# A fused cross-attention, self-attention and FFN kernel: scores of the next pair at the end of a step, key factors in turns, skewed transfers from ScalarE's queue, half of the FFN beside the last tile

**Profile.** How to read it: one execution, slowest core, us unless ns; L and a number is a source line. 1 busy time by engine, 2 the same in 40 slices (tenths; PEclk the granted TensorE clock), 3 DMA queues, 4 the chain that set the end, 5 groups by cost and what they waited for, 6 DMA issues and landing times.

```text
span 762.5 us, 11198 instructions
## 1 busy us (share of the span) xinstructions
PE 585.5 (77%) x4533; PEld 352.1 (46%) x4533; DVE 352.5 (46%) x789; ACT 184.3 (24%) x428; POOL 206.3 (27%) x152
## 2 busy tenths in 40 slices
PE   4895858559974995599579748974997825999997
PEld 2742436336543643464455335643645512444443
DVE  5821532471275128324821580185135053996534
ACT  0221114121413331241124122413331210222121
POOL 0232324130504131332315030504101005993000
PEclk9797979968995998599779968995998965999999
DMA  8909808924770674079227904770360300440101
GB/s 334 394 14 390 361 17 295 309 64 178 261 233 14 257 235 179 14 301 283 88 91 275 317 16 168 248 241 15 111 194 0 85 1 28 165 139 1 56 1 55
DMA packets 41619, 122.49 MB, mean 161 GB/s; under 512 B 19544, under 2 KB 21336, under 8 KB 36704
## 3 DMA queue, kind: packets, MB, share of 16 engines
q1 hardware_dynamic: 41568, 121.78, 45.7%
HBM read 111.28 MB, written 10.49 MB: 160 GB/s over the span
## 4 chain that ended last, share of the span: by engine, by line
PE 41%; DVE 22%; DMA 20%; POOL 7%; issue 5%; ACT 3%; SPq 1%; DVEq 0%; POOLq 0%
DVE area L1030 10%; DMA skew<-area 7%; PE s_ps L964 7%; PE w_ps L951 7%; PE s_ps L710 7%; DMA area<-in_kt_dram 6%; PE w_ps L725 5%; DMA area<-skew 5%; PE w_ps L689 5%; POOL area L397 5%; PE u_ps L798 3%; PE s_ps L662 2%; ACT area L529 1%; PE w_ps L822 1%; DVE area L1102 1%
## 5 line engine op out<-in xcount | busy, mean ns | idle before, releaser
L1030 DVE BATCH_NORM_STATS2 area<-area 128x6 f32<-128x384 f32 (+1 forms) x208 | 98.9, 544 | 6.1 <-DMA area<-in_nat_dram 6.1
L1071 DVE CUSTOM_DVE_ANT_0 area<-s_ps,area 128x512 f32<-128x512 f32 (+1 forms) x32 | 17.8, 574 | 150.0 <-PE s_ps L710 150.0
L798 PE MATMUL u_ps<-area 128*64 128x384 f32 (+1 forms) x416 | 74.1, 501 | 11.5 <-ACT area L492 11.5
L710 PE MATMUL s_ps<-area 128*64 128x512 f32 (+1 forms) x384 | 69.4, 511 | 6.8 <-DMA area<-in_kt_dram 6.8
L403 POOL TENSOR_TENSOR area<-area 128x512 f32<-128x512 f32 (+1 forms) x24 | 31.0, 1322 | 155.9 <-ACT area L483 155.9
L689 PE MATMUL w_ps<-area 128*64 128x128 f32 x384 | 38.1, 386 | 39.8 <-POOL area L397 39.8
L951 PE MATMUL w_ps<-area 128*128 128x512 f16 x256 | 62.0, 387 | 6.5 <-DVE area L1201 6.5
L725 PE MATMUL w_ps<-area 128*128 128x128 f32 x512 | 63.1, 283 | 0.0
L725 PEld LDWEIGHTS w_ps<-area 128*128 128x128 f32 x512 | 60.2, 197 | 6.2 <-issue 5.7
L397 POOL TENSOR_TENSOR area<-area 128x16 f32<-128x16 f32 (+1 forms) x16 | 39.2, 2447 | 87.7 <-DVE area L1045 87.7
L408 POOL TENSOR_TENSOR area<-area 128x1 f32<-128x1 f32 x16 | 8.8, 547 | 196.0 <-DVE area L1141 196.0
(11 more groups left out here) (153 smaller groups left out, 864.5 us busy)
## 6 DMA issues: line engine op xcount, KB each, us to landing
area<-in_nat_dram SPq DMA_DIRECT2D x48, 768.0 KB, 8.5
area<-in_kt_dram SPq DMA_DIRECT2D x24, 1536.0 KB, 7.2
area<-in_wf_dram SPq DMA_DIRECT2D x32, 256.0 KB, 8.2
skew<-area SPq DMA_DIRECT2D x8, 1024.0 KB, 8.0
area<-in_wf_dram SPq DMA_DIRECT2D x16, 512.0 KB, 3.4
area<-in_aw_dram SPq DMA_DIRECT2D x4, 1024.0 KB, 11.9
area<-skew SPq DMA_DIRECT2D x16, 256.0 KB, 5.0
area<-in_x_dram SPq DMA_DIRECT2D x8, 256.0 KB, 7.4
```

The lines of the kernel that those rows point to most:

```text
L710: ins = pe.matmul(S[ch][u * L:(u + 1) * L, 0:n], a_sb[:, c, u * L:(u + 1) * L], x[:, u, c, :], start=(c == 0), stop=(c == KC - 1))
L798: ins = pe.matmul(U[u * L:(u + 1) * L, 0:DC], pT[g % 2][0:m, i, u * L:(u + 1) * L], nat[0:m, j, u, :], start=(j == 0), stop=(j == NJ - 1))
L1030: dve.bn_stats(st[b][0:m, 2 * j + u, :], nat[0:m, j, u, :]).then_inc(s["key_stats"], 1)
```

**Old kernel.**

| | us |
|---|---|
| median of 3 runs (range) | 765.09 (761.77 to 765.3) |
| profiled execution, its own time | 764.4 |
| its span | 762.5 |
| 0 to 104.6: start-up and step 0 | 104.6 |
| 104.6 to 530.7: steps 1 to 6 | 426.1 (71.0 each) |
| 530.7 to 649.0: steps 7 to 9, first weight blocks | 118.3 |
| 649.0 to 762.5: FFN and last stores | 113.5 |

**Computes.**

```
x = x + xattn(layernorm(x), ctx)   # one head, queries 64, keys 1601, both layer-normed again, softmax, Wo
x = x + attn(layernorm(x))         # 16 heads of 32, length 64, scores + q . rel_emb[i - j], softmax
x = x + ffn(layernorm(x))          # 512 -> 2048 -> 512, exact gelu, weights rounded to -1, 0, 1 by their mean magnitude
```

**Patch.**

**Scores.** Step n now makes the scores of pair n+1, in the order chunk 0, chunk 1, tail, chunk 2, spread over the end of the step; `scores_out` (ScalarE) copies them into `sc`, and `scale_scores` multiplies `sc` by the factors in PSUM. **Factors.** `spread_factors` (ScalarE) copies each factor over 64 columns, and `key_factors` transposes these 13 tiles; `rb` and `p_scale` are gone. The second multiplication is done by VectorE while it copies the transposed tile out of PSUM (`pt_scale` in place of `pt_out`). **Offsets.** The query's part of the score offset is a row sum: `key_offsets` on GpSimd and `key_offset_sums` on ScalarE. One of the two normalising passes over `x` goes (its epsilon is put into the variance). **Skew.** ScalarE issues the store and the loads. The addition of the skewed scores (`radd`) and the scaling of the probabilities (`probs_scale`) move from VectorE to GpSimd. **Start.** The product `xwvo` moves from ahead of step 0 into it, and is centred afterwards. **End.** There are 8 steps. The rest of tile 7's attention follows, partly between blocks of the FFN, whose first half needs tiles 0 to 3 alone; `hidden` has two PSUM banks in place of three, and 8 weight blocks are made ahead in place of 3. **SyncE.** Its order in a step is: the `nat` groups, with weight pieces in between, then `load_x`, `load_kt(n+1, 2)`, and chunks 0, tail and 1 of pair n+2.

The core of the diff, without blank lines; of the `step` functions the removed lines, and the parts for n == 0, are left out:

```diff
+                pool.wait_ge(s["x_turned"], t + 1)
+                pool.tensor_tensor(y, y, wrow, ALU.mult).then_inc(s["cq_terms"], 1)
...
+            def radd(t):
+                pool.wait_ge(s["clip_done"], t + 1)
+                pool.wait_ge(s["skew_loaded"], 32 * (t + 1))
+                pool.tensor_tensor(ssb, ssb, rsk, ALU.add).then_inc(s["radd_done"], 1)
+            def probs_scale(t):
+                pool.wait_ge(s["row_scale_step"], 5 * (t + 1))
+                pool.tensor_tensor(psb, psb, rows16[:, 4, :].unsqueeze(2).to_broadcast([P, H, L]), ALU.mult).then_inc(s["probs_ready"], 1)
...
+                else:
+                    for f in range(3):
+                        neg(f)
+                if t is not None:
+                    radd(t)
+                if r is not None:
+                    row_rstd(r, "ln2_var", "ln2_rstd", VE2, RS2)
+                    add_fb2(r)
+                if more:
+                    rstd(p + 1, 0)
+                    key_offsets(p + 1)
+                else:
+                    neg(3)
+                    neg(4)
+                if t is not None:
+                    probs_scale(t)
+                if more:
+                    rstd(p + 1, 1)
+                row_rstd(p, "ln1_var", "ln1_rstd", VE1, RS1)
+                add_abo(p)
...
+            neg(5)
+            neg(6)
+            row_rstd(LAST_T - 1, "ln2_var", "ln2_rstd", VE2, RS2)
+            add_fb2(LAST_T - 1)
+            neg(7)
+            radd(LAST_T)
+            for f in range(AHEAD, AHEAD + EXP_AFTER + 1):
+                neg(f)
+            probs_scale(LAST_T)
+            for f in range(AHEAD + EXP_AFTER + 1, KF):
+                neg(f)
+            row_rstd(LAST_T, "ln2_var", "ln2_rstd", VE2, RS2)
+            add_fb2(LAST_T)
...
+            def key_offset_sums(t):
+                act.wait_ge(s["cq_terms"], t + 1)
+                at_least(act, s["cq_done"], t)
+                act.activation(y, y, ACT.Identity, bias=0.0, scale=1.0, accum_out=sm(CQR)).then_inc(s["cq_sum"], 1)
+                act.wait_ge(s["cq_sum"], t + 1)
+                act.activation(sm(CQ + t), sm(CQR), ACT.Identity, bias=sm(CC), scale=1.0).then_inc(s["cq_done"], 1)
+            def spread_factors(p, g):
+                n, m = group(g)
+                act.wait_ge(s["rs_ready"], 2 * p + (1 if g < 2 else 2))
+                at_least(act, s["rb_ps"], 4 * p)
+                act.copy(spread[0:m, 4 * g:4 * g + n, :].rearrange("p n (u q) -> p (n u) q", u=2),
+                         rs[p % 2][0:m, 8 * g:8 * g + 2 * n].unsqueeze(2).to_broadcast([m, 2 * n, L])).then_inc(s["factors_spread"], 1)
+            def scores_out(p, ch):
+                n = CW if ch < NCH else TAIL
+                act.wait_ge(s["chunk_scored"], 4 * p + PLACE[ch] + 1)
+                act.copy(sc[:, chunk(ch)], S[ch][:, 0:n]).then_inc(s["scores_taken"], 1)
...
+                exps(p)
...
                 if t is not None:
                     q_out(t)
                     k_out(t)
+                    g_out(t)
+                    skew_store(t)
                 if r is not None:
                     ctx_out(r)
+                for i in wms[0:2]:
+                    magnitude(i)
                 if t is not None:
+                    skew_load(t)
+                context_scale(p)
+                if more:
+                    yTx_out(p + 1)
...
+                for i in wms[2:3]:
+                    magnitude(i)
+                cT_out(p)
+                if more:
+                    a_out(p + 1)
+                    key_offset_sums(p + 1)
                 if t is not None:
                     row_exp(t)
+                if more:
+                    scores_out(p + 1, 0)
+                for i in wms[3:4]:
+                    magnitude(i)
                 if r is not None:
                     z_out(r)
+                if more:
+                    spread_factors(p + 1, 0)
+                    spread_factors(p + 1, 1)
+                    scores_out(p + 1, ORDER[1])
+                    scores_out(p + 1, ORDER[2])
+                yT_out(p)
                 if t is not None:
                     probs_out(t)
+                if more:
+                    scores_out(p + 1, ORDER[3])
+                    spread_factors(p + 1, 2)
+                    spread_factors(p + 1, 3)
+                for i in wms[4:6]:
                     magnitude(i)
+            for n in range(NT):
                 step(n)
+            q_out(LAST_T)
+            k_out(LAST_T)
+            g_out(LAST_T)
+            skew_store(LAST_T)
+            ctx_out(LAST_T - 1)
+            skew_load(LAST_T)
...
                     for i in range(n):
-                        j = 4 * g + i
-                        for u in range(2):
-                            dst = W[g][u * L:(u + 1) * L, i * P:(i + 1) * P] if g < 3 else U[u * L:(u + 1) * L, DC:DC + TAIL]
-                            one = rs[p % 2][0:m, 2 * j + u:2 * j + u + 1].to_broadcast([m, L])
-                            ins = pe.matmul(dst, one, ident_f[0:m, 0:m], start=True, stop=True)
+                        dst = W[g][:, i * P:(i + 1) * P] if g < 3 else S[3][:, 0:TAIL]
+                        ins = pe.transpose(dst, spread[0:m, 4 * g + i, :], ident_f[0:m, 0:m])
...
+                more = p + 1 < NT
+                key_factors(p)
...
+                if t is not None:
+                    q_rows(t)
+                if n == LAST_T:
                     small_sums()
                 if t is not None:
+                    k_rows(t)
+                if n == LAST_T:
+                    small_max()
+                turn_probs(p, 0)
                 if t is not None:
+                    relative(t)
                 if r is not None:
+                    att_values(r)
+                turn_probs(p, 1)
+                weighted(p, 0)
+                turn_probs(p, 2)
+                weighted(p, 1)
+                turn_probs(p, 3)
+                weighted(p, 2)
+                weighted(p, 3)
+                if more:
+                    x_turn(p + 1)
                 if t is not None:
                     att_scores(t)
...
+                if r is not None:
+                    att_o(r)
+                turn_context(p)
+                if more:
+                    a_rows(p + 1)
                 if t is not None:
                     values(t)
+                if more:
+                    scores(p + 1, ORDER[0])
+                xattn_o(p)
                 if r is not None:
                     z_turn(r)
+                if more:
+                    scores(p + 1, ORDER[1])
+                    scores(p + 1, ORDER[2])
+                y_turn(p)
                 if t is not None:
+                    att_turn(t)
+                if more:
+                    scores(p + 1, ORDER[3])
+            for n in range(NT):
                 step(n)
+            q_rows(LAST_T)
+            k_rows(LAST_T)
+            relative(LAST_T)
+            att_values(LAST_T - 1)
+            att_o(LAST_T - 1)
+            values(LAST_T)
+            att_scores(LAST_T)
...
-                    pe.wait_ge(s["z_low_ready"], NT if h else NT)
+                    pe.wait_ge(s["z_low_ready"], NT if h else NT // 2)
...
+                if i == Z6_AT:
+                    z_turn(LAST_T - 1)
+                if i == PROBS_AT:
+                    att_turn(LAST_T)
+                if i == VALUES_AT:
+                    att_values(LAST_T)
+                if i == O_AT:
+                    att_o(LAST_T)
+                if i == Z7_AT:
+                    z_turn(LAST_T)
...
+            def pt_scale(p, g):
+                n, m = group(g)
+                dve.wait_ge(s["pt_turned"], 4 * p + g + 1)
+                at_least(dve, s["tile_weighted"], NJ * p + (4 * (g - 1) if g >= 2 else 0))
+                dve.tensor_tensor(pT[g % 2][0:m, 0:n, :].rearrange("p n (u q) -> p (n u) q", u=2),
+                                  W[2 - g % 2][0:m, 0:n * P].rearrange("p (x q) -> p x q", q=L),
+                                  rs[p % 2][0:m, 8 * g:8 * g + 2 * n].unsqueeze(2).to_broadcast([m, 2 * n, L]), ALU.mult).then_inc(s["pt_taken"], 1)
...
+                pt_scale(p, 0)
+                pt_scale(p, 1)
+                reciprocal(p)
+                pt_scale(p, 2)
+                pt_scale(p, 3)
+                stats(0)
...
+                if not more:
+                    ternary(0)
+                    ternary(1)
                 if t is not None:
                     clip(t)
+                stats(1)
+                if r is not None:
+                    x2_sum(r)
+                stats(2)
+                if r is not None:
+                    x2_norm(r)
+                if not more:
+                    ternary(2)
+                stats(3)
                 if t is not None:
+                    row_shift(t)
+                    v_out(t)
+                stats(4)
+                if not more:
+                    ternary(3)
```

(28 more changed lines are left out.)

766 lines of the change are left out of this document (364 added, 402 removed).

**After the run.**

| | before | after |
|---|---|---|
| median of 4 runs (range), us | 764.41 (761.77 to 765.3) | 694.93 (688.08 to 698.28) |
| ratio, 95% interval | | 0.909 (0.901 to 0.916) |
| profiled execution / its span | 764.4 / 762.5 | 698.28 / 696.5 |
| mean granted clock | 0.871 | 0.909 |

The kernel is 69.5 us faster, and 27 us slower than the 668 that I gave, inside the range of 638 to 704.

A forecast was written before the change was run, and what follows sets the result against it. No engine was full, so waits set a step, and TensorE itself the FFN. Start and steps 1 to 6 give 458.5, plus 76, 126.4 and 5.2: span 666, median 668 us; 8-in-10 range 638 to 704.

The forecast's parts named there:

- start, to T: Before step 1: T, the end of the last chunk of scores, comes at 98 us; step 1 began at 104.6 before.
- step 7 to the FFN: Step without scores or statistics but with weight blocks: 76 us, so the FFN begins at 534.5 where it began at 649.3.
- FFN and end: 64 half-blocks, tile 7's remainder and stalls in the first blocks: 126.4 us, plus 5.2 for last results and stores.
- the walked step: Steady step summed operation by operation from the end of the last score chunk: falls from 71 to 61 us.
- Rival C: Skew loads collide with `nat` loads or hand-overs add up: step 66 us, kernel 698; chance 0.33, shared with a weight-starvation case.
- The wait behind `x1_sum`: VectorE's list late in a steady step: waits for the last group's `rstd` and for `row_rstd`, 1.1 us added.
- the wait before `row_scale`: VectorE in a steady step: `row_exp` stands behind `key_offset_sums`, which waits for GpSimd's `key_offsets`; 1.9 us added.
- Rival B: Chain is shorter because some waits and stalls go: step 56.5 us, kernel 641; chance 0.16.
- the idle clock: End of a steady step: after idling, TensorE's `y_turn`, `att_turn` and last chunk run slower; 2.5 us.
- the FFN's stall: First eight FFN blocks, paced by VectorE and GpSimd: TensorE stalls 8.4 us for `parts(7)`, and 0.5 behind it.
- A: The main forecast: steps of 61 us, kernel 668 us (650 to 682), chance 0.47.
- Rival D: Slower than before: ScalarE waits in `skew_load` for a late store, holding up `context_scale`; at 28 us, 776; chance 0.03.

The follow-up runs named there:

- experiment 1: Changed kernel with skew store and skew loads issued by SyncE again, ahead of the step's `nat` loads in the same queue: 658.53 us, ratio 0.860.
- experiment 2: Changed kernel, ScalarE still issuing the skew transfers, but SyncE starts a step's `nat` loads only after the skew loads have landed: 670.11 us, ratio 0.875.
- experiment 9: Experiment 8's kernel with TensorE's values of tile r, and ScalarE's copies of them, ahead of tile t's relative scores and their copies: 652.97 us, ratio 0.854.
- Experiment 7: Experiment 1's kernel with `radd` and `probs_scale` given back from GpSimd to VectorE: 666.97 us, ratio 0.872.
- Experiment 8: Experiment 1's kernel with ScalarE's exponentials of the self-attention's rows ahead of the three key offset sums: 649.0 us, ratio 0.850.

**Why the prediction was near, and where it failed.**

The stages against the prediction's own sums, for the changed kernel and for experiment 1's, in which the loads are quick:

| us | predicted | after | experiment 1 |
|---|---|---|---|
| start, to T | 98 | 95.5 | 97.8 |
| step 1 | 55.5 | 63.5 | 57.0 |
| steps 2 to 6 | 305 | 326.5 | 291.1 |
| step 7 to the FFN | 76 | 78.5 | 78.8 |
| FFN and end | 131.6 | 132.5 | 132.7 |
| span | 666 | 696.5 | 657.3 |

**The term that failed** is one in the walked step: "the loads (1.3 us of issue, 5.3 us of way) at about 29.4, which is hidden within half a us by `clip`". The 5.3 came from a row of the kernel before, in which the loads stand on SyncE's queue and the `nat` loads behind them on the same one. I took the order of one queue for a property of the transfer. On a queue of its own, beside the other, it is 17.5 to 21.6. The stages behind it came 8 us late in step 1 and 21.5 in the next five, 29.5 of the 30.5 by which the span was off. This is the net of two errors that go against each other. Against experiment 1 the slow loads cost 6.5 us in step 1 and 35.4 in the next five, and without them the walk would have been 1.5 us short in step 1 and 13.9 too long in the five. So it is partly luck that 668 lies as near as it does. The store stands in the same sentence at 8.2 us, as in the kernel before, where two `nat` loads stand ahead of it on SyncE's queue; it takes 3.9 in the step shown. In the step shown, T is 288.8: the loads are issued at T + 16.7 and land at T + 34.9, where the walk had 22.8 and 29.4.

**Rival C** named the place ("the skew loads, small pieces, now run beside the `nat` loads and not between them"), and its 66 us a step and 698 us lie near the 65.3 and 694.9 that came. Its mechanism was half right. It let the statistics be late by 3 us and hand-overs add 2 more. In the trace the statistics are on time, and it is the skew loads themselves that are late. The row of the page (line, busy us, mean ns, idle before):

```profile
L1166 DVE BATCH_NORM_STATS2 area<-area 128x6 f32<-128x384 f32 (+1 forms) x208 | 99.3, 546 | 3.3 <-DMA area<-in_nat_dram 3.3
```

The Trainium skill (DMA: Bandwidth & Descriptors, Issuing engines are not separate DMA queues) says that transfers issued by different engines interleave on the same 16 DMA engines. The trace agrees, and adds what the sentence leaves open: beside another queue the second load of small pieces took 17.5 to 21.6 us, ahead on one queue 4.8 to 6.3, and alone 4.7 to 5.8 (experiment 2).

**What held.** With the loads quick, a step is 58.2 us where the walk had 61. The order of the path held (query products, second turn, `clip`, VectorE's list, `y`), and its terms were too large in sum. In experiment 1's step at 273 the second turn of probabilities begins 13.2 us after T (15.0 predicted), `x_turn` 23.4 (25.8), `clip` 26.1 (27.5), `y` is done at 51.3 (54.4), and the step ends at 58.0 (61). Of the 3 us, 1.8 are gone before that second turn: TensorE waits 1.75 us for `ctx_out` and not 2.4, and the terms before it were 1.1 us too large together. The wait behind `x1_sum` is 0.23 us in place of 1.1, the one before `row_scale` 1.46 (1.9). TensorE's idle time before `y_turn` is 7.3 us (7.5), and its transposes then take 1.12 (1.08 in the earlier trace rows). The last chunk's 12 products took 3.3 to 4.3 us in experiment 1 and in four of the six steps of the changed kernel, and 2.8 in the other two (3.3 predicted). In the changed kernel's step shown they took 4.3, and from 345 to 352 us the granted clock was 0.58 of 2.4 GHz, near its lower level of 1.2. I had not priced the same thing behind the wait of 2.25 us, where 16 products of L871 took 4.49 us for 2.80; but with this wait gone, in experiment 9, the kernel was no faster.

**GpSimd's share.** `radd` took 2.35 and `probs_scale` 1.90 us (2.6 each predicted, bounds 2.0 and 5); the one with the broadcast operand is the quicker. Experiment 7 gives what the move is worth, 2 us a step.

**The start** came 2.5 us early, and **step 7** 2.5 late. **The FFN** was 0.9 late: TensorE's waits for `parts` were 7.3 us (8.9 predicted).

**Rival B** asked for the wait before `row_scale`, the idle clock and half of the FFN's stall to go, at 641 us. Experiment 8 takes that wait away, and it is worth 9.5 us, 1.6 a step. Without the slow loads a step of 58.2 lies between A's 61 and B's 56.5. **Rival D** asked for a store that lands 26 us after its issue; it landed after 3.9 to 8.1. ScalarE waits for the store alone, and GpSimd for the loads, so that even loads of 20 us did not hold up `context_scale`.
